# Operations reordered between the delta-rule heads and the shared experts of a one-core transformer block

## What was changed

The first low split of w1 moves on VectorE from between the last triangular updates to behind them, and ScalarE's high split of w3 moves one level later. The mean square and reciprocal root of heads 2 and 3 are taken for one head at a time, with the second sum in bank 5. The remaining adds of head 2 are done together ahead of the end of the first pair of tiles, and the splits of tiles 0 and 1 move behind the statistics of tile 3. On TensorE the order of sums and projections follows, the w3 half of `shared_up(0, 1, 0, 2)` is no longer kept apart from the w1 half by the turns of tiles 2 and 3, and the counts of the spare products of `keep_warm` change.

```diff
--- before.py
+++ after.py
@@ -509,9 +509,10 @@
                 pool.tensor_tensor(y, v, half[:, 0:1].unsqueeze(2).broadcast_to([P, NT, hi - lo]),
                                    ALU.pow).then_inc(S["pow_done"], 1)
             power_heads(2 * NT + 3, 0, 2)
-            power_heads(2 * NT + 4, 2, 4)
+            power_heads(2 * NT + 4, 2, 3)
+            power_heads(2 * NT + 5, 3, 4)
             for p in range(NT // 2):
-                power(2 * NT + 5 + p, 2 * p, 2)
+                power(2 * NT + 6 + p, 2 * p, 2)
 
             pool.wait_ge(zeroed, 48)
             pool.wait_ge(S["slot_ready"], 1)
@@ -942,6 +943,7 @@
             pe.wait_ge(S["weighted"], 4 * H)
             solved(2, 4)
             solved(3, 5)
+            keep_warm(bank[7][:, :], 1)
             pe.wait_ge(S["o_ready"], 2)
             attended(2, 7)
             pe.wait_ge(S["pow_wanted"], 2 * NT + 3)
@@ -960,14 +962,15 @@
 
             out_projection(0, 0, NT)
             square_sums(2, 4)
-            square_sums(3, 4)
-            out_projection(1, 0, NT)
+            out_projection(1, 0, 2)
+            square_sums(3, 5)
+            out_projection(1, 2, NT)
             for lo in (0, 2):
                 for h in (2, 3):
                     out_projection(h, lo, lo + 2)
 
-            pe.wait_ge(S["pow_wanted"], 2 * NT + 4)
-            keep_warm(bank[7][:, :], 2)
+            pe.wait_ge(S["pow_wanted"], 2 * NT + 5)
+            keep_warm(bank[7][:, :], 5)
 
             def turn_normed(t):
 
@@ -985,13 +988,12 @@
                 pe.wait_ge(w_lo[which], n + 1)
                 return piece(which, b)
 
-            def shared_up(e, f, lo=0, hi=NT, sides=(0, 1)):
+            def shared_up(e, f, lo=0, hi=NT):
                 n = e * FC + f
                 if n >= 2:
                     pe.wait_ge(S["prod_ready"], n - 1)
                 ts = slice(lo * P, hi * P)
-                for j in sides:
-                    name = ("h1_done", "h3_done")[j]
+                for j, name in ((0, "h1_done"), (1, "h3_done")):
                     w = use_piece(j, e, e)
                     fs = slice(f * P, (f + 1) * P)
                     last = products(bank[2 * (n % 2) + j][:, ts],
@@ -1016,10 +1018,9 @@
             keep_warm(bank[7][:, :], 1)
             pe.wait_ge(S["xr_lo"], 2)
             shared_up(0, 0, 0, 2)
-            shared_up(0, 1, 0, 2, (0,))
             turn_normed(2)
             turn_normed(3)
-            shared_up(0, 1, 0, 2, (1,))
+            shared_up(0, 1, 0, 2)
             pe.wait_ge(S["xr_lo"], NT)
             shared_up(0, 0, 2, NT)
             pe.wait_ge(S["xnT_ready"], 3 * NT)
@@ -1305,6 +1306,7 @@
                         high(0, 0, 0, 0)
                     if pair == 1 and l == 3:
                         squares(1)
+                    if pair == 1 and l == NLV - 1:
                         high(1, 0, 0, 0)
                 if pair == 0:
                     keep_fir(3)
@@ -1796,22 +1798,20 @@
                 after(dve, dve.tensor_scalar(v, by_heads(bank[b])[:, :, lo:hi], 1.0 / DV, 1e-5, ALU.mult, ALU.add),
                       S["pow_wanted"])
 
+            for n in range(2 * NLV):
+                update(1, n // 2, n % 2)
+                if n in (3, 5):
+                    add_attended(n // 2 - 1, 7)
+                if n < 2 * H:
+                    weigh(n)
+            mean_square(0, 2, 6)
+
             def low(which, n, b):
 
                 dve.wait_ge(w_hi[which], n + 1)
                 split, raw = splits[which][b], raws[which][b]
                 dve.tensor_tensor(split[:, 1, :], raw[:, :] if b else raw, split[:, 0, :].bitcast(F32),
                                   ALU.subtract).then_inc(w_lo[which], 1)
-
-            for n in range(2 * NLV):
-                update(1, n // 2, n % 2)
-                if n in (3, 5):
-                    add_attended(n // 2 - 1, 7)
-                if n == 2 * NLV - 2:
-                    low(0, 0, 0)
-                if n < 2 * H:
-                    weigh(n)
-            mean_square(0, 2, 6)
 
             def head_rsqrt(lo, hi):
 
@@ -1832,20 +1832,23 @@
                 dve.scalar_tensor_tensor(out=x[:, t, :], in0=bank[n % 4][:, :], scalar=orr[:, H * t + h:H * t + h + 1],
                                          in1=x[:, t, :], op0=ALU.mult, op1=ALU.add).then_inc(S["x2_done"], 1)
 
+            low(0, 0, 0)
             low(1, 0, 0)
             add_attended(2, 7)
             head_rsqrt(0, 2)
             add_attended(3, 6)
             for t in range(NT):
                 add_projected(0, t)
-            mean_square(2, 4, 4)
+            mean_square(2, 3, 4)
             for t in range(2):
                 add_projected(1, t)
-            head_rsqrt(2, 4)
+            mean_square(3, 4, 5)
             for t in range(2, NT):
                 add_projected(1, t)
+            head_rsqrt(2, 3)
             for t in range(2):
                 add_projected(2, t)
+            head_rsqrt(3, 4)
 
             def split_low(t):
 
@@ -1863,12 +1866,9 @@
 
             for t in range(NT):
                 if t == 2:
-                    add_projected(2, 2)
+                    for u in range(2, NT):
+                        add_projected(2, u)
                     end_pair(0)
-                    add_projected(2, 3)
-                if t == 3:
-                    split_low(0)
-                    split_low(1)
                 add_projected(3, t)
                 dve.wait_ge(S["x2_done"], turn_of(3, t) + 1)
                 do(dve.bn_stats(stats[:, t, :], x[:, t, :]))
@@ -1876,6 +1876,8 @@
                 if t % 2:
                     dve.tensor_scalar(rs_in[:, t - 1:t + 1], mv[:, t - 1:t + 1, 1], 1e-5, None,
                                       ALU.add).then_inc(S["pow_wanted"], 1)
+            split_low(0)
+            split_low(1)
             end_pair(1)
             split_low(2)
             split_low(3)
```

## What the kernel has to compute

```
o = probs[..., 0:1] * local_s + ... + probs[..., 3:4] * delta_out + probs[..., 4:5] * v_direct
o = o * rsqrt(mean(o * o, -1) + eps) * norm_w          # for each token and head
x = x + o.reshape(b, l, H * DV) @ Wo.T                 # four heads of 128
h = layernorm(x)
z = silu(h @ sw1.T) * (h @ sw3.T) @ sw2.T              # shared experts
y = sum over experts e: gate_e * (silu(h @ w1[e].T) * (h @ w3[e].T) @ w2[e].T)
x = x + y + z
```

## The kernel as it stood

| | |
|---|---|
| median of 3 | 425.04 us (424.64 to 431.16) |
| profiled execution, its own time | 431.16 us |
| its span | 429.3 us |
| mean granted clock | 0.99 |
| busy: PE, DVE, ACT, POOL | 406.2, 320.7, 189.1, 84.1 us |

### Its profile

How to read it: one execution, slowest core, us unless ns; L and a number is a source line. 1 busy time by engine, 2 the same in 40 slices (tenths; PEclk the granted TensorE clock), 3 DMA queues, 4 the chain that set the end, 5 groups by cost and what they waited for, 6 DMA issues and landing times.

```text
span 429.3 us, 8250 instructions
## 1 busy us (share of the span) xinstructions
PE 406.2 (95%) x3202; PEld 288.6 (67%) x3202; DVE 320.7 (75%) x578; ACT 189.1 (44%) x252; POOL 84.1 (20%) x80
## 2 busy tenths in 40 slices
PE   6999999999988989999999999999996999999994
PEld 4953458644434656688775688888884888888873
DVE  5642536696698999897789775956449799999966
ACT  1113322678634211023422355324417888887731
POOL 1000001000022720216771100457100000000064
PEclk9999999999989999999999999999998999999999
DMA  7999997937304531039000300277499899999535
GB/s 266 430 430 421 435 382 278 319 91 196 125 2 125 146 95 33 2 116 377 3 2 0 101 2 0 89 303 208 89 424 379 302 360 367 380 389 419 207 124 194
DMA packets 18226, 92.42 MB, mean 215 GB/s; under 512 B 3456, under 2 KB 5264, under 8 KB 11152
## 3 DMA queue, kind: packets, MB, share of 16 engines
q1 hardware_dynamic: 15168, 78.82, 49.5%
q10 hardware_dynamic: 1488, 8.93, 5.9%
q0 software_dynamic: 1536, 4.20, 2.9%
HBM read 82.25 MB, written 12.08 MB: 220 GB/s over the span
## 4 chain that ended last, share of the span: by engine, by line
PE 75%; DVE 10%; DMA 5%; issue 3%; POOL 2%; SPq 2%; ACT 2%; ACTq 0%; POOLq 0%; DVEq 0%
PE bank L981 31%; PE bank L796 8%; PE bank L746 6%; PE bank L720 6%; PE bank L575 3%; PE bank L625 3%; PE bank L602 3%; PE bank L649 3%; DMA early<-wffn_in 2%; PE bank L958 2%; SPq L376 2%; POOL early L537 2%; DVE part L1611 2%; PE bank L770 2%; DVE ring L1611 1%
## 5 line engine op out<-in xcount | busy, mean ns | idle before, releaser
L1611 DVE SCALAR_TENSOR_TENSOR part<-ring,cols,part 128x504 f32<-128x504 f32 (+13 forms) x64 | 42.7, 726 | 0.2
L746 PE MATMUL bank<-xnT,ring 128*128 128x512 f32 (+1 forms) x96 | 39.4, 564 | 0.7 <-ACT xnT L1143 0.7
L796 PE MATMUL bank<-ring 64*64 64x64 f32 (+1 forms) x960 | 36.3, 225 | 2.4 <-POOL ring L484 1.3
L796 PEld LDWEIGHTS bank<-ring 64*64 64x64 f32 x960 | 31.8, 135 | 9.6 <-issue 5.7
L475 POOL TENSOR_TENSOR small<-small 128x1 f32<-128x1 f32 (+2 forms) x12 | 12.1, 1005 | 129.9 <-DVE small L1487 67.0
L720 PE MATMUL bank<-early,ring 128*32 128x512 f32 (+15 forms) x512 | 32.9, 396 | 0.5 <-DVE early L1630 0.5
L746 PEld LDWEIGHTS bank<-xnT,ring 128*128 128x128 f32 x96 | 18.3, 197 | 18.2 <-issue 16.4
L1611 DVE SCALAR_TENSOR_TENSOR ring<-bank,cols,ring 128x504 f32<-128x504 f32 (+2 forms) x36 | 26.3, 733 | 5.0 <-ACT ring L1206 4.1
L484 POOL TENSOR_TENSOR ring<-ring,consts 128x256 f32<-128x256 f32 x20 | 16.6, 857 | 48.1 <-DVE ring L1746 32.4
L1338 ACT ACTIVATE rows<-bank 128x512 f32<-128x512 f32 x19 | 11.3, 597 | 30.0 <-PE bank L981 28.4
L720 PEld LDWEIGHTS bank<-early,ring 128*32 128x32 f32 x512 | 14.0, 110 | 15.3 <-issue 11.6
(11 more groups left out here) (274 smaller groups left out, 932.2 us busy)
## 6 DMA issues: line engine op xcount, KB each, us to landing
early<-wffn_in SPq DMA_DIRECT2D x19, 1024.0 KB, 8.1
ring<-ctxT_in SPq DMA_DIRECT2D x4, 2048.0 KB, 20.1
ring<-ctx_in SPq DMA_DIRECT2D x4, 2048.0 KB, 34.5
raw1b<-wffn_in SPq DMA_DIRECT2D x7, 1024.0 KB, 7.8
raw3b<-wffn_in SPq DMA_DIRECT2D x7, 1024.0 KB, 6.8
raw2b<-wffn_in SPq DMA_DIRECT2D x6, 1024.0 KB, 8.1
ring<-firw_in SPq DMA_DIRECT2D x4, 1024.0 KB, 5.1
xs<-zeros_in ACTq DMA_DIRECT2D x1, 3840.0 KB, 13.9
```

Source lines behind the costliest of these rows:

```text
L746: last = pe.matmul(bank[QB[g % 3]][:, ts], wqkv[:, j, c, h * P:(h + 1) * P], xnT[:, c, ts], start=(c == 0), stop=(c == DC - 1))
L796: last = pe.matmul(dst[s, d], left[s, L * t:L * (t + 1)], right(s, t), start=True, stop=True)
L1611: return dve.scalar_tensor_tensor(out=d, in0=s, scalar=w, in1=d, op0=ALU.mult, op1=ALU.add)
```

## Timing with the edit

Change in run time: +1.3%.

| | before | changed |
|---|---|---|
| median of 7 | 425.89 us (424.64 to 431.16) | 431.97 us (428.21 to 435.34) |
| ratio | | 1.0129, 95% interval 1.0087 to 1.0171 |
| span of the profiled execution | 429.3 us | 432.1 us |
| busy PE, DVE, ACT, POOL | 406.2, 320.7, 189.1, 84.1 us | 408.7, 320.0, 189.0, 82.8 us |

The change makes the kernel slower by 1.3%, or 5.5 us (0.0129 x 425.9). The medians lie 6.1 us apart; the ratio is of more executions, without those of either kernel that fell in a slower state at a lower granted clock. The two profiled executions differ by only 2.8 us, so single traces have to be compared part by part.

What follows compares the result with a forecast made beforehand. The prediction took a dependent chain through TensorE and VectorE to the shared experts' products as the bound; splits ending 4.6 us later gave 425.04 + 4.6 = 429.6 us, stated as 429.5 us, range 426.5 to 432.5.

Steps and rivals of the forecast that it cites:

- The low half of w1a, moved ahead of the adds: On VectorE, behind the last triangular update: adds begin later by its 2.2 to 2.7 us less 0.6, about 1.9 us.
- Heads 2 and 3 one at a time: VectorE's norm of heads 2 and 3 in two parts: four more small operations of about 0.2 us, 0.8 us more.
- The order of adds and splits: On VectorE, head 2's adds precede the first pair's end; splits follow tile 3's statistics, ending at 246.4 instead of 241.8 us.
- The added warm-up products: On TensorE, they only fill the wait; the five hold it to about 242.6 us, before the turned tiles matter.
- What delays the first product was to delay the end: TensorE runs on in one piece from the shared experts' products, 52.46 us, so the 4.6 us delay reaches the end.
- The feared way to a slower time, half clock in the gap near 245 us: TensorE, idle some 2 us, gets half clock; the following 6 us of products take twice as long: about 435 us; slower 0.10.

## Review

### Why the prediction came out right in total and wrong in its parts

The changed kernel took 431.97 us, in a forecast of 429.5 us with a range of 426.5 to 432.5, and it was slower by 1.3% where 1% was forecast. That the total fell near the upper end of the range was luck, as two errors offset each other: the loss in the stretch up to the shared experts was 2.5 us, not 4.6, and about 3.0 us of the 5.5 were lost behind it, which the forecast hadn't seen.

- **The main cause** has two parts. The stretch from VectorE's last-but-one triangular update, the landmark, to the first 512-column product of the shared experts grew from 41.97 to 44.48 us, 2.5 us. Behind it lie the other 3.0 us, and about 2.5 of them come from GpSimd: its program is one wait and one operation longer, and it started its scatter of the rows to the experts' blocks 3.5 us after VectorE had written their places (the slots) instead of 1.1. With one more GpSimd operation alone, whose result nobody reads, the kernel before took 2.5 us more (interval 0.6 to 4.4), its stretch unchanged; with two GpSimd operations taken out again, the changed kernel lost only 2.9 us instead of 5.5, its stretch unchanged at 44.48 us. The half microsecond left is within the intervals.
- **The low half of w1a, moved ahead of the adds, was to cost 1.9 us: wrong, and the step that failed most.** Moved alone, it made the stretch 0.30 us shorter (41.67 us). Its duration was read off as 2.2 to 2.7 us and charged to the path, less 0.6. But it had not stood in a free gap: it took 2.73 us and held back the next triangular update, which came 2.99 us after the one before it and comes after 2.56 us without it. And VectorE had waited for GpSimd's power until 222.8 us anyway, 0.94 us and not the 0.6 that was taken off. In the new place the two low splits take 2.28 and 2.29 us, not 2.73 and 2.94, and the adds begin 9.38 us from the landmark instead of 9.30.
- **Heads 2 and 3 one at a time, 0.8 us: nearly right in the stretch, with the wrong reason.** Alone it made the stretch 1.03 us longer. The four small operations of 0.2 us are there; besides, VectorE waits 0.86 us for TensorE at the third add of head 1, now that the second sum stands between the projections, where it had waited 0.61 us at the first. Its larger cost, the GpSimd operation that it adds, was not in the forecast: alone the part cost 3.1 us in all.
- **The order of adds and splits was to cost the rest of the 4.6 us, about 1.9: right in direction, twice too large.** Alone, and also as the difference when put back, it cost 0.9 us of the stretch. In the changed kernel the first products start 3.1 us later against the landmark, but 0.57 us come back: from the turns of tiles 2 and 3 to the third half block behind them TensorE took 4.31 us before (246.29 to 250.60 us) and takes 3.74 us now (246.66 to 250.40 us).
- **The added warm-up products were to fill a wait only: wrong for one of them.** The one ahead of the third attended block stands on TensorE's path to the projections, and without it the stretch is 0.86 us shorter: VectorE's third add of head 1, which waits for a projection, starts that much earlier. The five in the later wait cost the stretch nothing: the order, worth 0.91 us with two of them in place, was worth 0.92 us when it went together with a cut from five to two.
- **What delays the first product was to delay the end, hardly more or less, since TensorE runs in one piece behind the stretch: right for the stretch's own loss, but not enough.** The chain of waits showed one piece of 52.46 us of products from 257 us on, so the loads and scatters beside it looked free; in a second execution of the same kernel the chain ran through GpSimd's scatters. The scatter comes ahead of transfers on which the wait of TensorE near 325 us depends. That wait was 0.2 and 1.2 us in two profiled executions and 3.2 to 6.5 us in eight, at half clock afterwards, and the late scatter makes the long one more frequent: none of five profiled executions with it had the short wait, two of five without it had, and the times of all executions fit, as 2 of 12 with one more GpSimd operation took 427.5 us or less, against 16 of 23 of the kernel before. How it does so was not isolated. The ticket rows, which GpSimd scatters next, are not delayed (they start 33.7 us behind the end of the stretch in all ten traces), but the second block's weights are requested about 1 us later (35.4 to 35.7 us behind the end of the stretch instead of 34.2 to 34.7), and they and the ticket rows move at the same time.
- **The feared way to a slower time, half clock in the gap near 245 us, did not come**: TensorE's granted clock was 1.00 from 240 to 257 us in both kernels. Half clock showed at the wait for weights, before the change too.

That GpSimd's delay is a fetch of instructions is supported, not shown to the last: the trace has a packet on an instruction queue between 275 and 276 us, between the slots (273.57 us) and the first scatter (277.10 us), and in every trace where the scatter is early the packet comes no earlier than it. The profile doesn't say which engine's instructions the packet carries. The Trainium skill, "Runtime: NRT & Kernel Launch", section "Instruction fetch mechanics", says that an engine's program is refilled in blocks of 256 instructions by a DMA queue of the sequencer, and that crossing a block's boundary is mostly hidden. That instructions come by a DMA queue while the program runs fits the packets of this trace; no run here shows the size of a block. If the delay is such a crossing, it was not hidden here but cost 2.2 us in front of the scatter (3.31 instead of 1.12 us), and the measurement decides.

### What to carry to other kernels

Compare the traces of two variants from a landmark just ahead of the change, as this stretch repeated to 0.01 us while whole executions of the same kernel lay up to 10 us apart. A long operation that seems to fill a gap may be what holds its successor; look at when the successor could have started before charging the move. After any change in the number of operations of an engine, look also far behind it, at the first thing that this engine does after a long idle time: "issue" in place of a releaser there is a delay that the order of the work doesn't explain.

### What the runs showed of the hardware that was not expected

- One wait and one operation more in GpSimd's program delayed a scatter that comes some 47 us behind them by 2.2 us (from 1.12 to 3.31 us behind its releaser); in the changed kernel, which has them too, two operations fewer moved it from 3.53 back to 1.11 us.
- The low splits of 128 x 2048 took 2.28 and 2.29 us beside GpSimd's power of 8 columns, and 2.73 and 2.94 us where GpSimd's sum of 128 x 512 still ran beside them ahead of the power. That sum took 1.27 us without a split beside it and 3.20 us with one; the power took 3.62 and 3.69 us beside the splits and 1.64 us elsewhere.
- When TensorE stood for 3.2 to 6.5 us (eight executions), its granted clock was 0.50 for the products that followed, for some 3 us in one execution and 7 us in another; when it stood for 1.2 us and 0.2 us, the clock stayed at 1.00.
